# Graph network kernel: edges and node features on two load queues, direct halves of the scaled nodes, and norms and split placed among the first build batches

**Profile.** One profiled execution on the slowest core, in us unless ns is written; L12 is line 12 of the kernel. 1 busy time (PEld: TensorE's weight loads), 2 busy tenths in 40 slices (PEclk: granted clock), 3 DMA queues, 4 the chain that ended last, 5 costly groups with the idle time before them and its releaser, 6 DMA issues.

```text
span 1095.7 us, 17181 instructions
## 1 busy us (share of the span) xinstructions
PE 922.7 (84%) x6997; PEld 599.1 (55%) x6997; DVE 609.5 (56%) x1603; ACT 404.9 (37%) x897; POOL 69.5 (6%) x91
## 2 busy tenths in 40 slices
PE   2358999999999999999999787958874776777997
PEld 1346667866755567755655454654434434454654
DVE  5889999977749734632302762634633654435222
ACT  0888999953650103640200312642103401220300
POOL 4000000000000000000000005030033100020000
PEclk9989999999999999999999987978996796889999
DMA  5010000009800020030000026732123100141002
GB/s 161 0 28 1 1 2 1 2 25 398 329 1 1 1 61 1 1 120 1 1 1 1 1 63 226 206 92 103 33 59 90 55 1 1 30 179 58 7 1 60
DMA packets 39452, 65.81 MB, mean 60 GB/s; under 512 B 3604, under 2 KB 27389, under 8 KB 38852
## 3 DMA queue, kind: packets, MB, share of 16 engines
q1 hardware_dynamic: 34302, 45.14, 12.0%
q0 software_dynamic: 4176, 17.86, 5.1%
q10 hardware_dynamic: 886, 1.61, 0.5%
HBM read 28.29 MB, written 36.31 MB: 59 GB/s over the span
## 4 chain that ended last, share of the span: by engine, by line
PE 59%; DVE 27%; ACT 4%; another core or an unknown queue 4%; DMA 3%; issue 3%; POOL 0%; ACTq 0%; DVEq 0%; SPq 0%; POOLq 0%
PE psum L2993 25%; DVE region L1051 7%; DVE region L1044 6%; PE psum L2518 6%; PE psum L2406 6%; PE psum L2747 2%; PE psum L2483 2%; PE psum L2311 2%; PE psum L2824 2%; PE psum L2944 2%; PE psum L2815 2%; DVE region L1636 2%; PE psum L2336 1%; PE psum L2975 1%
## 5 line engine op out<-in xcount | busy, mean ns | idle before, releaser
L2993 PE MATMUL psum<-adj,region 128*128 128x448 fp8e4 x1050 | 202.2, 352 | 0.1
L2993 PEld LDWEIGHTS psum<-adj,region 128*128 128x128 f16 x1050 | 102.5, 98 | 92.8 <-DVE region L1829 0.5
L2336 PE MATMUL psum<-region 128*128 128x200 bf16 (+2 forms) x1176 | 111.3, 229 | 27.2 <-DVE region L1051 18.9
L2336 PEld LDWEIGHTS psum<-region 128*128 128x128 bf16 x1176 | 93.5, 99 | 61.6 <-DVE region L1051 33.4
L2137 ACT ACTIVATE region<-psum 128x512 fp8e4<-128x512 f32 (+6 forms) x111 | 62.4, 597 | 88.7 <-PE psum L2975 25.4
L2993 PE MATMUL psum<-region 128*128 128x448 fp8e4 (+2 forms) x426 | 83.5, 358 | 12.1 <-DVE region L1829 12.1
L1636 DVE CAST region<-psum 128x512 fp8e4<-128x512 f32 (+2 forms) x87 | 47.9, 598 | 81.9 <-remote 29.7
L2311 PE MATMUL psum<-adj,region 128*128 128x448 fp8e4 x350 | 92.1, 356 | 0.0
L1979 ACT ACTIVATE adj<-psum 128x400 fp8e4<-128x400 f32 x196 | 86.4, 519 | 14.9 <-PE psum L2340 14.3
L1051 DVE TENSOR_TENSOR region<-iota_key,region 128x1200 bf16<-128x1200 bf16 x147 | 91.1, 671 | 0.0
L1044 DVE TENSOR_TENSOR region<-iota_lo,region 128x3072 bf16<-128x3072 bf16 x49 | 85.5, 1745 | 5.5 <-PE psum L2340 5.3
(11 more groups left out here) (375 smaller groups left out, 1288.2 us busy)
## 6 DMA issues: line engine op xcount, KB each, us to landing
both_table<-adj SPq DMA_DIRECT2D x1, 10000.0 KB, 28.7
adj_table<-adj SPq DMA_DIRECT2D x1, 10000.0 KB, 54.8
region<-dk_dram SPq DMA_DIRECT2D x2, 1568.0 KB, 6.1
adj_table<-region SPq DMA_DIRECT2D x1, 2704.0 KB, 8.9
half_table<-region SPq DMA_DIRECT2D x2, 832.0 KB, 5.4
both_table<-region SPq DMA_DIRECT2D x1, 1650.0 KB, 8.8
xs_dram<-nodebuf SPq DMA_DIRECT2D x1, 1600.0 KB, 5.2
nodebuf<-xs_dram SPq DMA_DIRECT2D x1, 1600.0 KB
```

The source lines that it names most:

```text
L2336: pe.matmul(psum[:, q % BUILD_BANKS, i * KEYS + k0:i * KEYS + k1], hot_lo[:, r, c, j, :, i], hot_key[:, r, c, j, k0:k1, i], start=(n == 0) ...
L2993: last = pe.matmul(psum[:, b, 0:width], here[:, t, k, :], rows, start=(t == 0 and k == 0), stop=(t == n_src - 1 and k == 1))
```

**Starting point.**

- Median time of 3 runs: 1092.81 us (1091.0 to 1097.24)
- Profiled execution: its own time, its span: 1097.5 us, 1095.7 us
- Busy over the span: TensorE, VectorE, ScalarE: 84%, 56%, 37%
- VectorE busy, 90 to 120 us and 120 to 150 us: 30.00 of 30.00 us in both
- Packing of the edges (L984) starts: 9.18 us
- Last link of the normalisation chain (L1006) starts: 29.30 us
- Keys of the four edge groups (L1014 to L1019), VectorE: 29.40 to 37.98 us
- Short chain after the reduce of the squares (L1027) ends: 48.28 us
- First build matmul of TensorE (L2336) starts: 57.79 us
- Period of a batch on VectorE (L1044 and three of L1051): 3.44 us
- Last compare of batch 6 (L1051) ends: 81.69 us

**Task.**

```python
def _layernorm(x, axis=-1, eps=1e-05):
    m = jnp.mean(x, axis=axis, keepdims=True)
    v = jnp.var(x, axis=axis, keepdims=True)
    return (x - m) / jnp.sqrt(v + eps)

def _priv_conv(h, src, dst, n, Wl, bl, Wr, scale):
    xn = _l2norm(h)
    agg = jax.ops.segment_sum(xn[src], dst, num_segments=n)
    h_norm = jnp.linalg.norm(h, axis=-1, keepdims=True)
    out = _l2norm(agg) * h_norm * scale
    out = out @ Wl + bl + h @ Wr
    return _l2norm(out)

h = jnp.maximum(_layernorm(x, axis=-1), 0.0)
x = x + _L0_gnn_ref(h, edge_index, ...)      # two _priv_conv layers
h = jnp.maximum(_layernorm(x, axis=-1), 0.0)
x = x + _L1_gnn_ref(h, edge_index, ...)      # a graph U-net on the same edges
```

**Change tried.**

`src` and the features are issued from ScalarE's queue at once, `dst` alone from SyncE's; the features no longer wait for the edges. Ten of the 25 compares stay ahead of the feature statistics, 15 come after them, and with these the row numbers. The reduce of the squares and the norms move from before batch 0 to before batch 2. ScalarE writes the high half directly, four tiles at a time behind pairs 9 to 15, and VectorE makes the low half tile by tile in four pieces, before batches 3, 4, 5 and 6.

```diff
@@ -58,7 +58,10 @@
 BATCHES = WINDOWS // BATCH
 PAIRS = WINDOWS // 2
 BATCH_PAIRS = BATCH // 2
-SPLIT_BATCH = 3
+COMPARED_FIRST = 10
+NORM_BATCH = 2
+HI_PAIRS = 9
+LO_BATCHES = {3: (0, 7), 4: (7, 13), 5: (13, 19), 6: (19, TILES)}
 HOT_STEPS = 1 + CHUNKS
 BUILD_BANKS = 6
 COUNT = 0.125
@@ -661,7 +664,6 @@
         @block.sync
         def _(sp):
             sp.dma_start(dst_in, a["dst"].rearrange("(p c) -> p c", p=EP)).then_inc(edges_in, DMA)
-            sp.dma_start(src_in, a["src"].rearrange("(p c) -> p c", p=EP)).then_inc(edges_in, DMA)
             sp.wait_ge(edges_packed, 1)
             sp.dma_start(edges.rearrange("(p c) -> p c", p=EP), packed).then_inc(table_in, DMA)
             sp.wait_ge(table_in, DMA)
@@ -985,11 +987,13 @@
             step(nc.vector.tensor_scalar(last_window, dst_in.rearrange("p (c k) -> p c k", k=GRAIN)[:, :, GRAIN - 1], 3, None,
                                          ALU.logical_shift_right))
             step(nc.vector.tensor_copy(last_f, last_window))
+            def compare_windows(c0, c1):
+
+                for c in range(c0, c1):
+                    nc.vector.tensor_scalar(later[:, c, :], iota_window[0:EP, :], last_f[:, c:c + 1], None, ALU.is_gt).then_inc(windows_compared, 1)
+
             dve.wait_ge(more_consts, 2)
-            for c in range(LASTS):
-                nc.vector.tensor_scalar(later[:, c, :], iota_window[0:EP, :], last_f[:, c:c + 1], None, ALU.is_gt).then_inc(windows_compared, 1)
-            dve.wait_ge(windows_counted, 1)
-            nc.vector.tensor_scalar(row_i[:].rearrange("p (g o) -> p g o", o=1), psum[:, 4:4 + GROUPS, 32:33], float(ROWS - 1), None, ALU.min).then_inc(rows_known, 1)
+            compare_windows(0, COMPARED_FIRST)
 
             dve.wait_ge(x_in, 2 * DMA)
             for t in range(TILES):
@@ -1004,6 +1008,9 @@
             step(nc.vector.tensor_scalar(spread, spread, 1.0 / FEAT, 1e-5, ALU.mult, ALU.add))
             rsqrt(inv, spread, tiny[:, 11, :])
             nc.vector.scalar_tensor_tensor(shift, shift, -0.5, inv, ALU.mult, ALU.mult).then_inc(centered, 1)
+            compare_windows(COMPARED_FIRST, LASTS)
+            dve.wait_ge(windows_counted, 1)
+            nc.vector.tensor_scalar(row_i[:].rearrange("p (g o) -> p g o", o=1), psum[:, 4:4 + GROUPS, 32:33], float(ROWS - 1), None, ALU.min).then_inc(rows_known, 1)
 
 
             def edge_keys(g):
@@ -1021,11 +1028,6 @@
             dve.wait_ge(consts_ready, 11)
             for g in range(GROUPS):
                 edge_keys(g)
-            dve.wait_ge(h0_squared, 1)
-            step(nc.vector.tensor_reduce(ss, tiles(region3[:, 0:PAD]), AX.X, ALU.add))
-            inverse_norms(unit, norm0, ss)
-            nc.vector.tensor_scalar(unit, unit, UNIT_SCALE, None, ALU.mult).then_inc(scaled0, 1)
-
             dve.wait_ge(vec_turned, 1)
             step(nc.vector.tensor_copy(vecs[:], psum[:, 7, 0:V_ROWS]))
             nc.vector.tensor_copy(ident16[:], ident[:]).then_inc(ident16_ready, 1)
@@ -1037,9 +1039,20 @@
                 r, late = b % 2, b == BATCHES - 1
                 if b >= 2:
                     dve.wait_ge(pair_done, (b - 1) * BATCH_PAIRS)
-                if b == SPLIT_BATCH:
-                    dve.wait_ge(hi0_ready, 1)
-                    nc.vector.tensor_tensor(parts0[:, :, 1, :], tiles(region3[:, PAD:2 * PAD]), parts0[:, :, 0, :], ALU.subtract).then_inc(parts0_ready, 1)
+                if b == NORM_BATCH:
+                    dve.wait_ge(h0_squared, 1)
+                    step(nc.vector.tensor_reduce(ss, tiles(region3[:, PAD:2 * PAD]), AX.X, ALU.add))
+                    inverse_norms(unit, norm0, ss)
+                    nc.vector.tensor_scalar(unit, unit, UNIT_SCALE, None, ALU.mult).then_inc(scaled0, 1)
+                    dve.wait_ge(scaled0, 1)
+                if b in LO_BATCHES:
+                    t0, t1 = LO_BATCHES[b]
+                    dve.wait_ge(hi0_ready, -(-t1 // 4))
+                    for t in range(t0, t1):
+                        last = nc.vector.scalar_tensor_tensor(parts0[:, t, 1, :], tiles(nodebuf[:])[:, t, :], unit[:, t:t + 1], parts0[:, t, 0, :],
+                                                              ALU.mult, ALU.subtract)
+                    if t1 == TILES:
+                        last.then_inc(parts0_ready, 1)
                 lo_of = by_edge[:, 0, b].rearrange("p c (j i) -> p (c j) i", i=2)
                 nc.vector.tensor_tensor(hot_lo[:, r].rearrange("p c j n i -> p (c j) n i"),
                                         iota_lo[:].rearrange("p (o n) i -> p o n i", o=1).broadcast_to((P, CHUNKS * BATCH_PAIRS, P, 2)),
@@ -1907,8 +1920,8 @@
 
         @block.scalar
         def _(act):
+            act.dma_start(src_in, a["src"].rearrange("(p c) -> p c", p=EP)).then_inc(edges_in, DMA)
             act.wait_ge(pads_zeroed, 1)
-            act.wait_ge(edges_in, 2 * DMA)
             load_x(act, x_in)
             act.dma_start(vec_rows[V_IN_B:V_IN_B + 1, :], row_of(a["L1_gnn_in_b"])).then_inc(weights_in, DMA)
             for row, name in ((V_DN_B, "dn_b"), (V_DN_G, "dn_g"), (V_DN_BETA, "dn_beta"), (V_POOL, "pool_w"),
@@ -1922,13 +1935,13 @@
                 last = nc.scalar.activation(x, x, ACT.Relu, bias=tiny[:, 0, t:t + 1], scale=tiny[:, 1, t:t + 1])
             last.then_inc(h0_ready, 1)
             act.wait_ge(h0_ready, 1)
-            nc.scalar.activation(region3[:, 0:PAD], nodebuf[:], ACT.Square).then_inc(h0_squared, 1)
+            nc.scalar.activation(region3[:, PAD:2 * PAD], nodebuf[:], ACT.Square).then_inc(h0_squared, 1)
 
             def scale_nodes(t0, t1):
 
                 for t in range(t0, t1):
-                    last = nc.scalar.activation(tiles(region3[:, PAD:2 * PAD])[:, t, :], tiles(nodebuf[:])[:, t, :], ACT.Copy, scale=tiny[:, 4, t:t + 1])
-                last.then_inc(scaled0, 1)
+                    last = nc.scalar.activation(parts0[:, t, 0, :], tiles(nodebuf[:])[:, t, :], ACT.Copy, scale=tiny[:, 4, t:t + 1])
+                last.then_inc(hi0_ready, 1)
 
             def keep_edges(g):
 
@@ -1944,10 +1957,6 @@
             for g, (t0, n) in enumerate(GROUPS4):
                 act.wait_ge(h0_turned, g + 1)
                 nc.scalar.activation(h0t[:, t0 * P:(t0 + n) * P], psum[:, 4 + g % 3, 0:n * P], ACT.Copy).then_inc(h0t_ready, 1)
-            act.wait_ge(scaled0, 1)
-            scale_nodes(0, TILES)
-            act.wait_ge(scaled0, 2)
-            nc.scalar.activation(parts0[:, :, 0, :], tiles(region3[:, PAD:2 * PAD]), ACT.Copy).then_inc(hi0_ready, 1)
             act.sem_inc(bank_free, BUILD_BANKS)
             adj_dests = adj[:, :].rearrange("p (t n) -> p t n", t=TILES)
 
@@ -1955,9 +1964,7 @@
 
                 c0, c1 = 2 * n * BATCH * WIN, min(2 * (n + 1) * BATCH * WIN, COLS)
                 act.wait_ge(bank_free, BUILD_BANKS + c1 // (2 * WIN))
-                if n == 0:
-                    act.wait_ge(parts0_ready, 1)
-                else:
+                if n > 0:
                     act.wait_ge(excess_ready, n)
                 nc.scalar.activation(excess_junk[:, :, 0:c1 - c0], adj_dests[:, :, c0:c1], ACT.Relu,
                                      bias=below_full[:], accum_out=excess[:, n:n + 1], saturate=False).then_inc(excess_ready, 1)
@@ -1979,6 +1986,10 @@
                 nc.scalar.activation(adj_dests[:, :, 2 * WIN * q:2 * WIN * (q + 1)],
                                      psum[:, q % BUILD_BANKS, 0:2 * KEYS].rearrange("p (j t) -> p t j", t=TILES),
                                      ACT.Copy, scale=COUNT, saturate=False).then_inc(bank_free, 1)
+                if 0 <= q - HI_PAIRS < len(GROUPS4):
+                    t0, n = GROUPS4[q - HI_PAIRS]
+                    act.wait_ge(scaled0, 1)
+                    scale_nodes(t0, t0 + n)
                 b, at = divmod(q - 2 * BATCH_PAIRS * BLOCK_BATCHES - FIRST_SUMS, BATCH_PAIRS * BLOCK_BATCHES)
                 if b >= 0 and at == 0:
                     first_sums(b)
```

**After the run.** The kernel now needs 0.84% more time.

| | before | after |
|---|---|---|
| Median time | 1093.76 us (12 runs, 1091.0 to 1097.24) | 1103.98 us (12 runs, 1097.56 to 1108.35) |
| Ratio, with its 95% interval | | 1.0084 [1.0062, 1.0106] |
| Span of the profiled execution | 1095.7 us | 1106.3 us |
| First build batch on VectorE starts | 48.98 us | 46.91 us |
| Batch 7 starts, batches 0 to 6 being done | 81.61 us | 91.70 us |

The change made the kernel slower by 0.8%. The whole loss arises between 47 and 92 us: the build starts 2.1 us sooner, its batch 7 starts 10.1 us later, and those 10.1 us are still there when the build ends. Everything behind takes almost the same time as before (868.9 us for 868.3). Both profiles are of executions slower than their kernel's median, 1097.5 us before and 1108.03 us after; their difference, 10.5 us, is close to that of the medians, 10.2 us.

What follows compares the result with a forecast made beforehand. VectorE was taken to set the pace of the build. The terms, −6.0 + 6.1 + 1.5 − 5.15 + 0.5 + 7.0, summed to +4.0 us, kept until the end: about 1096.8 us, range 1090 to 1102.

Steps and rivals of the forecast that it cites:

- a loss of 4.0 us at batch 7: Build on VectorE: the terms sum to +4.0 us when the seventh batch (number 6) is finished, kept until the end.
- within 0.5%: Whole kernel: time within 0.5% of the kernel before, chance 0.55; slower by over 0.5% had 0.37, faster 0.08.
- 0.5 us for batch 0 on TensorE: Build, batch 0 on TensorE: a loss of 0.5 us in the sum.
- I expect them at 14.5 to 15 us: Loads before the build: the node features, travelling with the edges, land at 14.5 to 15 us in place of 21.5.
- About 5.0 us instead of 3.48: Low half on VectorE, in the build: as 25 instructions it takes about 5.0 us instead of 3.48, +1.5 us.
- I put these new waits at 4.5 and 2.5 us: Build: pieces of the low half wait for ScalarE's high halves after pairs 9, 10 and 12; 4.5 and 2.5 us.
- still occupy VectorE: Build: the norms move behind batch 1 and still take 6.1 us of VectorE, so most of the 6 us goes back.
- Rows_known moves behind the statistics: Before the build: row numbers follow the statistics and 15 compares, so the gather is issued at about 28 instead of 20.0 us.
- The way to the other side: Features land at 11 us, high halves come 3 us sooner; the build ends 3 us earlier, at about 1090 us.

**Why the prediction was wrong.**

The forecast was 1096.8 us, between 1090 and 1102, with a loss of 4.0 us at batch 7 and "within 0.5%" the likeliest case. Measured were 1103.98 us and a loss of 10.1 us there: ratio 1.0084 [1.0062, 1.0106]. The places where VectorE would gain and lose, and the sign of the sum, were right. Three terms were sized too kindly, by 3.9, 1.7 and 0.9 us; a fourth, 0.5 us for batch 0 on TensorE, came to nothing. A further 1.0 us of the missed time is that the forecast started from the median of three runs, 1092.8 us, where twelve gave 1093.8.

**The main cause of the loss**: VectorE, which sets the pace of the build, got 7.9 us of waits for the high halves, 6.1 us of norms and 3.2 us of extra instructions for the low half inside the build. Against that stand only a 5.15 us wait that went away and a start 2.1 us sooner. The waits arise because the pieces of the low half need high halves that ScalarE makes behind pairs of the batch just written. That the waits, the largest of these amounts, cause most of the loss is shown by experiment: with the four pieces of the low half made before batches 5 to 8 instead of 3 to 6, and nothing else changed, the kernel took 1098.32 us, 5.7 us less than the changed kernel, and the ratio to the kernel before fell from 1.0084 to 1.0032 [1.0011, 1.0052]. With the row numbers first and the norms ahead of the build as well it was 0.9987 [0.9969, 1.0004]. Counted from the start of the feature statistics, which leaves the landing of the features out, the build was over after 205.9 us before and 218.0 us in the changed kernel. Each put back alone, the later pieces gave back 6.5 of these 12.1 us, the row numbers first 2.4 us and the norms ahead of the build 2.5 us; all three together gave back 12.0 us. The landing, 2.0 us sooner, is the rest of the way to the measured 10.1.

**"I expect them at 14.5 to 15 us": the step that failed by the largest amount.** The forecast let the loads of the edges and of the features overlap almost wholly. The features landed at 19.45 us in the profile of the changed kernel, and at 16.8, 17.4 and 18.0 us in three further kernels with the same loads in which VectorE waited for them. The chain behind the landing was sized well, 27.5 us to the first batch where the forecast had about 28, so the build started at 46.91 us instead of 43: 3.9 us of the 6 us that the sum was short. In an execution with the landing at 16.8 us it would be less. The trace before already showed the features' load with a fast part (98% of the DMA engines, 336 GB/s) and a slow tail (35%, 133 GB/s). Loaded together the two filled the engines, at 264 GB/s, but the changed kernel again ended in a tail of 28% and 103 GB/s from 12 us on. With the loads alone in the kernel before, the build began 1.7 us sooner and the ratio was 0.9987 [0.9971, 1.0003]; there the compares held VectorE until 19.7 us.

**"About 5.0 us instead of 3.48" for the low half.** It took 6.58 us: 0.264 us for each of the 25 instructions, where one instruction over all 3200 elements took 3.40 us, 0.136 us for every 128 elements. I had sized it by `bn_stats`, which takes 0.197 us for the same 128 elements; an instruction with another operation and a per-row factor isn't priced by that row. The term was 1.7 us short. The Trainium skill, page "VectorE: DVE Perf Modes", section "The TRN2 errata — SBUF-src ops pay a fixed extra latency per instruction", says that a large tile pays a fixed latency once and many small ones pay it each. The two kernels go that way, with 3.2 us for 24 more instructions, but the operation changed as well, and no run here separates the two.

**"I put these new waits at 4.5 and 2.5 us".** They were 5.12 and 2.79 us, 0.9 us more. The first piece waits for pairs 9 and 10, the second for pair 12: each time for TensorE, then for ScalarE's copy of the pair and four scaled tiles. TensorE had stood idle for 7.66 and 7.28 us before these two batches, and the granted clock in them was 0.50, the lower of its two levels of 1.2 and 2.4 GHz (63.4 to 66.6 and 73.9 to 77.1 us); its groups of three matmuls took 0.51 us, where batch 0's took 0.35 at a granted clock of 1.00.

**The norms "still occupy VectorE".** They took 6.12 us, as predicted. Put ahead of batch 0 again, once, they gained 2.5 us in the trace with the late row numbers left as they were: of the idle time ahead of the build, only 1.9 us was left to hide them. With the row numbers first it is 7.75 us.

**"Rows_known moves behind the statistics".** Moving the row numbers behind the statistics cost what the forecast said: the gather was issued 12.8 us after the landing, 12.6 by the forecast. The row numbers were known 14 us later than before, but putting the compares first gained only 2.45 us, because VectorE then waited 7.75 us behind ScalarE.

**The way to the other side**, features at 11 us and halves 3 us sooner, did not happen; no landing before 16.8 us was seen.

**The range.** The three large errors went the same way, and together they were wider than the range allowed. With the landing alone sized rightly the forecast would have been about 1100.7 us, and a range of the same width would have held the time.

**What to carry to other kernels.**

When work is moved into a stage that one engine sets, it must depend only on results that are already there when that engine comes to it: two more batches of distance turned 7.9 us of waiting into 1.4 us here, with the same instructions. Before two loads are overlapped, look at the share of DMA engines in the tail and not at the mean rate; here the edges, on 30% of them, came 1.7 to 2.1 us later in company. Price a cut into tiles by a row with the same operation and operands, and look for the engine that will wait next.

**What the runs showed of the hardware.**

- Two loads on two queues delayed each other: the edges landed at 9.2 us when alone and at 10.9 to 11.3 us beside the features; the features' issue moved 7.7 us ahead and their landing 2.0 us in the two profiles.
- The landing of the same features, issued in the same way, varied between 16.8 and 19.5 us over the profiles of four kernels, not all on one chip. Whether that is what spreads the times is not shown: the changed kernel's runs spread over 10.8 us and those of the kernel before over 6.2, and both wait for the features; those of the kernel with late pieces, row numbers first and norms ahead of the build, where VectorE did not wait for them, spread over 8.3 us.
- In the changed kernel TensorE stood idle for 7.66, 7.28 and 4.68 us before batches 2, 3 and 4 and had a granted clock of 0.50 in each; after 1.22 us of idle before batch 1 and 1.80 us before batch 5 its groups of three matmuls took 0.36 us, as at 1.00. With the later pieces, the row numbers first and the norms ahead of the build together, the granted clock was 0.50 in batches 7 and 8, with no gap longer than 1.83 us right ahead of either.
- The second issue on ScalarE's queue (53 rows) lasted 9.57 us in the changed kernel and 5.35 us before; the instructions behind it waited that long.

```profile
1.61 0.86 ACTq L660 DMA_DIRECT2D nodebuf<-in_x  x1
2.50 9.57 ACTq L662 DMA_DIRECT2D nodebuf<-in_x  x1
12.10 1.28 ACTq L1926 DMA_DIRECT2D region<-in_L_gnn_in_b  x1
```

What holds the issue, and whether the packed edges going out lengthen the tail, was not tried.
